# Self-attention of a decoder layer: reordered steps on every engine, ALiBi tables on VectorE and ScalarE

## The diff under test

The arithmetic is the same. What moves:

- In the loop over steps, the parts beside the scores stand at other steps. The output product of sequence b goes from steps 6 and 7 of b + 1 to steps 1 and 3 of b + 2 (the last one behind the loop), the transposes of its normalised heads from step 5 to step 7, the second transposes back from step 3 to step 5, and the copies that they read stand in steps 5 and 2 of ScalarE. The transposes of the normed x1 go three sequences behind. On TensorE several of these stand between the step's scores and its transposes of probabilities, not behind them.
- The query products are cut in four by head tile, their high and low parts too; G[0] and G[1] are given out in another order.
- The layer norm on GpSimd is cut in parts (centre, rstd, scale) at separate steps. The statistics of x that GpSimd waited for in step 0 (sequences 2 to 7) are taken for 2 and 3 ahead of the loop, and for 4 to 7 one at a time in steps 2, 3, 5 and 6; their part of x comes in two loads, not one. On VectorE all four low parts of wq now stand ahead of those of the queries.
- The eight gathers of the rope table, issued by GpSimd behind the loop, are issued in steps 0 and 1 of sequences 1 to 4.
- The bias tables: 12 of 32 heads on VectorE and 20 on GpSimd before; 16 on VectorE and 16 on ScalarE now.
- The split of wo is made in two halves during sequences 1 and 2, not whole in sequence 0, half of the low parts of ctx go to VectorE, and the mask's two instructions go from behind sequence 0 into sequence 7.

```diff
-BIAS_DVE = 12
+BIAS_DVE = 16
...
-            sp.dma_start(x[:, 2:SEQS, :], io["x"][2:SEQS].rearrange("b p d -> p b d")).then_inc(sem["x_rest"], 16)
+            sp.dma_start(x[:, 2:4, :], io["x"][2:4].rearrange("b p d -> p b d")).then_inc(sem["x_third"], 16)
+            sp.dma_start(x[:, 4:SEQS, :], io["x"][4:SEQS].rearrange("b p d -> p b d")).then_inc(sem["x_rest"], 16)
...
-            def xn_of(c):
-                pool.wait_ge(sem["rstd0"], 3)
+            def centre_x(c):
+                pool.wait_ge(sem["mv0"], c + 1)
                 pool.wait_ge(sem["xn_transposed"], c - 1)
                 nc.gpsimd.tensor_tensor(xn[:, c % 2], x[:, c, :], mv0[:, c, 0:1].to_broadcast([P, DM]), ALU.subtract).then_inc(sem["xn_centred"], 1)
+
+            def scale_x(c):
+                pool.wait_ge(sem["rstd0"], 3 if c < 4 else 4)
                 pool.wait_ge(sem["xn_centred"], c - 1)
                 nc.gpsimd.tensor_tensor(xn[:, c % 2], xn[:, c % 2], rstd0[:, 1, c:c + 1].to_broadcast([P, DM]), ALU.mult).then_inc(sem["xn"], 1)
...
-            pool.wait_ge(sem["rel_loaded"], 16)
-            for h in range(BIAS_DVE, HEADS):
-                nc.gpsimd.tensor_scalar(bias[:, h, :], rel[:], slopes[h], None, ALU.mult).then_inc(sem["bias"], 1)
-                if h == 16:
-                    pool.wait_ge(sem["head_of_row_loaded"], 16)
-                    keys_by_head(0)
+            pool.wait_ge(sem["head_of_row_loaded"], 16)
+            keys_by_head(0, 0)
+            keys_by_head(0, 1)
+            rstd_of_x(2, 4, 3)
+            centre_x(2)
+            scale_x(2)
             for b in range(SEQS):
                 for s in range(STEPS):
+                    if s == 4 and b < SEQS - 1:
+                        keys_by_head(b + 1, 0)
+                    if s == 7 and 2 <= b:
+                        rstd_of_x1(b - 2)
                     below_max(STEPS * b + s)
                     if b == 0 and s == 0:
-                        rstd_of_x(2, SEQS, 3)
-                    if s == 0 and b < SEQS - 1:
-                        keys_by_head(b + 1)
-                    if s == 2 and 2 <= b:
-                        hs_of(b - 2)
-                    if b == 0 and s < 2:
-                        xn_of(2 + s)
-                    if b in (1, 3) and s in (4, 6):
-                        xn_of(b + 3 + (s == 6))
-                    if b in (5, 6) and s in (4, 6):
-                        ctx_low(2 * (b - 5) + (s == 6))
-                    if b == SEQS - 1 and s in (2, 3, 5, 6):
-                        i = (2, 3, 5, 6).index(s)
+                        centre_x(3)
+                    if b == 0 and s == 1:
+                        scale_x(3)
+                    if b == 0 and s == 7:
+                        rstd_of_x(4, SEQS, 4)
+                    if b in (1, 3):
+                        if s == 2:
+                            centre_x(b + 3)
+                        if s == 4:
+                            scale_x(b + 3)
+                        if s == 6:
+                            centre_x(b + 4)
+                    if b in (2, 4) and s == 2:
+                        scale_x(b + 3)
+                    if s == 5 and b < SEQS - 1:
+                        keys_by_head(b + 1, 1)
+                    if s == 6 and 2 <= b:
+                        centre_x1(b - 2)
+                    if s == 7 and 2 <= b:
+                        scale_x1(b - 2)
+                    if 1 <= b <= HALF and s < 2:
+                        i = 2 * (b - 1) + s
+                        if i == 0:
+                            pool.wait_ge(sem["pos_loaded"], 16)
+                            pool.wait_ge(sem["wq1_low"], 4)
+                        nc.gpsimd.indirect_dma_start(
+                            tables(i), None, io["rope"], bass.IndirectOffsetOnAxis(ap=pos[:, i:i + 1].bitcast(mybir.dt.uint32), axis=0),
+                        ).then_inc(sem["tables_loaded"], 16)
+                    if b in (5, 6) and s == 2:
+                        ctx_low(2 * (b - 5))
+                    if b == SEQS - 1 and 2 <= s < 6:
+                        i = s - 2
                         piece_low(nc, pool, m, sem, i % SLOTS, i, m["wqkv_hl"][:, FIRST_PIECES[i]])
-            pool.wait_ge(sem["pos_loaded"], 16)
-            pool.wait_ge(sem["wq1_low"], 4)
-            for b in range(SEQS):
-                nc.gpsimd.indirect_dma_start(
-                    tables(b), None, io["rope"], bass.IndirectOffsetOnAxis(ap=pos[:, b:b + 1].bitcast(mybir.dt.uint32), axis=0),
-                ).then_inc(sem["tables_loaded"], 16)
...
+            def bias_of(first, last):
+
+                for h in range(first, last):
+                    nc.vector.tensor_scalar(bias[:, h, :], rel[:], slopes[h], None, ALU.mult).then_inc(sem["bias"], 1)
+
             dve.wait_ge(sem["rel_loaded"], 16)
-            for h in range(BIAS_DVE):
-                nc.vector.tensor_scalar(bias[:, h, :], rel[:], slopes[h], None, ALU.mult).then_inc(sem["bias_dve"], 1)
+            bias_of(0, 4)
 
             def wq_low(u, h):
                 dve.wait_ge(sem["wq1_high"], 2 * u + h + 1)
                 nc.vector.tensor_tensor(wq[:, 1, 2 * h:2 * h + 2, 2 * u * P:2 * (u + 1) * P], wq_rows[h][:, :, 2 * u * P:2 * (u + 1) * P],
                                         wq[:, 0, 2 * h:2 * h + 2, 2 * u * P:2 * (u + 1) * P].bitcast(F32), ALU.subtract).then_inc(sem["wq1_low"], 1)
 
-            wq_low(0, 0)
-            wq_low(0, 1)
+            for u in range(2):
+                for h in range(2):
+                    wq_low(u, h)
+            dve.wait_ge(sem["x_third"], 16)
+            stats_of_x(2)
+            stats_of_x(3)
             kv_low(0)
-            q_low(0, 0, G[1])
-            wq_low(1, 0)
-            wq_low(1, 1)
+            bias_of(4, BIAS_DVE)
+            q_low(0, 0, 0, G[1])
+            q_low(0, 0, 1, G[1])
...
-                    if b == 0 and s == 0:
-                        q_low(0, 1, G[0])
-                        dve.wait_ge(sem["x_rest"], 16)
-                        for c in (2, 3, 4):
-                            stats_of_x(c)
-                    if b == 0 and s == 1:
-                        for c in (5, 6, 7):
-                            stats_of_x(c)
-                    if b == 0 and s == 2:
-                        dve.wait_ge(sem["wo1_high"], 1)
-                        nc.vector.tensor_tensor(wo[:, 1], wo_rows, wo[:, 0].bitcast(F32), ALU.subtract).then_inc(sem["wo1_low"], 1)
-                    if s == 0 and b >= 2:
-                        add_output(b - 2)
+                    elif s == 3:
+                        hs_low(b - 3)
+                    if b == 0:
+                        if s == 0:
+                            q_low(0, 1, 0, G[0])
+                        if s == 1:
+                            q_low(0, 1, 1, G[0])
+                        if s in (2, 3, 5, 6):
+                            dve.wait_ge(sem["x_rest"], 16)
+                            stats_of_x(4 + (2, 3, 5, 6).index(s))
...
                     if s == 1 and b >= 1:
                         normalise(b - 1, 0)
-                    if s == 1 and 2 <= b < SEQS:
-                        stats_of_x1(b - 2)
-                    if s == 4 and b >= 1:
+                    if s == 3 and b >= 2:
+                        add_output(b - 2)
+                    if s == 5 and b >= 1:
                         normalise(b - 1, 1)
-                    if s == 4 and 2 <= b < SEQS:
-                        hs_low(b - 2)
-                    if s == 6 and b >= 1:
+                    if s == 7 and b >= 1:
                         attn_low(b - 1)
...
+            act.wait_ge(sem["rel_loaded"], 16)
+            for h in range(BIAS_DVE, HEADS):
+                nc.scalar.activation(bias[:, h, :], rel[:], ACT.Copy, scale=slopes[h]).then_inc(sem["bias_act"], 1)
+                if h == BIAS_DVE + 7:
                     k_high(0)
-            q_high(0, 0, G[1])
-            q_high(0, 1, G[0])
+            for u in range(2):
+                for r in range(2):
+                    q_high(0, u, r, G[1 - u])
...
-                    if s == 7 and scores:
-                        copy_out(b, 0)
-                    if s == 3 and b >= 1:
+                        nc.scalar.copy(wo[:, 0, 2 * s:2 * s + 2], wo_rows[:, 2 * s:2 * s + 2]).then_inc(sem["wo1_high"], 1)
+                    if s == 2 and b >= 1:
                         copy_out(b - 1, 1)
-                    if s == 5 and b >= 1:
+                    if s == 6 and b >= 1:
                         attn_high(b - 1)
...
+                    if s == 5 and scores:
+                        copy_out(b, 0)
...
+                    if s == 0 and b >= 1:
+                        out_back(b - 1, 0)
+                    if s == 1 and b >= 2:
+                        if b >= SEQS - 1:
+                            pe.wait_ge(sem["x1"], b - 2)
+                        elif b % 2 == 1:
+                            pe.wait_ge(sem["kv_copied"], b // 2 + 2)
```

(162 more changed lines are left out.)

94 lines of the change are left out of this document (45 added, 49 removed).

## The program it belongs to

```python
def attn(hidden_states, Wq, Wkv, Wo):          # 32 heads of 16, one shared key and value head, ALiBi
    q = (hidden_states @ Wq).reshape(b, s, 32, 16)
    kv = hidden_states @ Wkv
    k, v = kv[..., :16], kv[..., 16:]
    scores = jnp.einsum('bqhd,bkd->bhqk', q, k) * 16 ** -0.5
    bias = slopes[:, None, None] * (pos[None, None, :] - pos[None, :, None])
    scores = jnp.where(causal, scores + bias, -jnp.inf)
    attn = jax.nn.softmax(scores, axis=-1)
    out = jnp.einsum('bhqk,bkd->bqhd', attn, v).reshape(b, s, h)
    return out @ Wo

x = x + attn(layernorm(x), L0_attn_Wq, L0_attn_Wkv, L0_attn_Wo)
x = x + xattn(layernorm(x), ctx, ctx, pos, mask, Wq, Wk, Wv, Wo)   # 32 heads of 128, 8 key heads, rope
x = x + ffn(layernorm(x), W_gate, W_up, W_down)                   # silu(gate) * up, then down
```

## Where the time went without the edit

| | before |
|---|---|
| median of 3 runs | 1059.59 us (1057.03 to 1060.97) |
| profiled execution | 1061.48 us, span 1059.7 us |
| TensorE (PE) busy | 970.2 us, 92% |
| VectorE (DVE) busy | 608.1 us, 57% |
| GpSimd (POOL) busy | 451.7 us, 43% |
| ScalarE (ACT) busy | 397.1 us, 37% |
| granted TensorE clock, mean | 0.959 |

### One profiled run, no edit

One profiled execution on the slowest core, in us unless ns is written; L12 is line 12 of the kernel. 1 busy time (PEld: TensorE's weight loads), 2 busy tenths in 40 slices (PEclk: granted clock), 3 DMA queues, 4 the chain that ended last, 5 costly groups with the idle time before them and its releaser, 6 DMA issues. The chain is left out here.

```text
span 1059.7 us, 15457 instructions
## 1 busy us (share of the span) xinstructions
PE 970.2 (92%) x5240; PEld 794.1 (75%) x5240; DVE 608.1 (57%) x1008; ACT 397.1 (37%) x1046; POOL 451.7 (43%) x429
## 2 busy tenths in 40 slices
PE   5487887777699999999999999999999989999998
PEld 5365666555588888888888888888888768888787
DVE  4565555555377667666676766676667683333201
ACT  2254434445225334353353343443433544333200
POOL 5555454566438246265264453552642422222100
PEclk9698989888899999999999999999999999999999
DMA  5010000102202012021021020120200102222001
GB/s 183 3 39 1 1 1 1 40 3 59 90 1 82 18 31 61 10 59 40 0 69 30 10 79 10 30 69 0 69 20 1 30 11 60 79 69 66 17 30 40
DMA packets 50953, 40.07 MB, mean 38 GB/s; under 512 B 4096, under 2 KB 42112, under 8 KB 50912
## 3 DMA queue, kind: packets, MB, share of 16 engines
q1 hardware_dynamic: 50528, 38.48, 12.2%
q0 software_dynamic: 384, 1.05, 0.3%
HBM read 37.43 MB, written 2.10 MB: 37 GB/s over the span
## 5 line engine op out<-in xcount | busy, mean ns | idle before, releaser
L698 PE MATMUL bank<-hsT_hl,cross_wqkv_hl 128*128 128x512 f32 x768 | 187.6, 394 | 0.0
L698 PE MATMUL bank<-cross_wo_hl,cross_outT_hl 128*128 128x512 f32 x768 | 186.7, 391 | 1.1 <-POOL cross_wo_hl L692 0.6
L698 PEld LDWEIGHTS bank<-cross_wo_hl,cross_outT_hl 128*128 128x128 f32 x768 | 142.9, 188 | 31.6 <-POOL cross_wo_hl L692 1.7
L698 PEld LDWEIGHTS bank<-hsT_hl,cross_wqkv_hl 128*128 128x128 f32 x768 | 141.9, 188 | 28.4
L872 POOL TENSOR_TENSOR cross_qT<-rotated,rotated_other_half 128x512 f32<-128x512 f32 x64 | 82.7, 1293 | 158.9 <-DVE rotated_other_half L914 158.5
L1012 ACT ACTIVATE cross_scores<-cross_scores,cross_negmax 128x128 f32<-128x128 f32 x256 | 99.8, 391 | 127.5 <-DVE cross_negmax L950 127.5
L698 PE MATMUL bank<-hsT_hl,ff_gate_upT_hl 128*128 128x512 f32 (+1 forms) x528 | 122.9, 395 | 2.7 <-DVE ff_gate_upT_hl L1214 2.7
L698 PEld LDWEIGHTS bank<-hsT_hl,ff_gate_upT_hl 128*128 128x128 f32 (+1 forms) x528 | 99.3, 188 | 25.5 <-DVE ff_gate_upT_hl L1214 3.1
L194 POOL TENSOR_TENSOR self_scores<-self_scores,self_negmax 128x512 f32<-128x512 f32 x64 | 68.9, 1076 | 98.8 <-DVE self_negmax L344 98.6
L698 PE MATMUL bank<-ctxT_hl,cross_wqkv_hl 128*128 128x512 f32 x384 | 94.3, 394 | 1.1 <-PEq L79 1.1
L912 DVE TENSOR_TENSOR rotated<-bank,cosT 128x512 f32<-128x512 f32 x80 | 55.2, 690 | 69.2 <-PE bank L698 68.6
(11 more groups left out here) (132 smaller groups left out, 1587.1 us busy)
## 6 DMA issues: line engine op xcount, KB each, us to landing
staged_rows<-in_wq SPq DMA_DIRECT2D x32, 256.0 KB, 2.8
staged_rows<-in_wo SPq DMA_DIRECT2D x32, 256.0 KB, 2.6
staged_rows<-in_wg SPq DMA_DIRECT2D x10, 256.0 KB, 2.8
staged_rows<-in_wu SPq DMA_DIRECT2D x10, 256.0 KB, 2.8
staged_rows<-in_wd SPq DMA_DIRECT2D x10, 256.0 KB, 2.7
staged_rows<-in_ctx SPq DMA_DIRECT2D x4, 512.0 KB, 3.9
staged_rows<-in_wk SPq DMA_DIRECT2D x8, 256.0 KB, 3.0
staged_rows<-in_wv SPq DMA_DIRECT2D x8, 256.0 KB, 3.1
```

Of the source, the lines that this page charges most:

```text
L698: i = nc.tensor.matmul(out, stationary[:, a], moving[:, b], start=(first and k == 0), stop=(last and k == 2))
```

## Measured

The edit saved 7.9% of the run time.

| | before | after |
|---|---|---|
| median | 1058.31 us (1056.57 to 1060.97, 4 runs) | 975.36 us (974.58 to 975.61, 4 runs) |
| ratio | | 0.9213 (95% interval 0.919 to 0.9236) |
| profiled execution, span | 1061.48 us, 1059.7 us | 975.51 us, 973.7 us |
| TensorE busy | 970.2 us, 92% | 943.3 us, 97% |
| granted clock, mean | 0.959 | 0.995 |

The account below looks back on a forecast made before the run. Self-attention, 0 to 284 us, was taken as bound by TensorE's list, held up by waits. Terms 14 + 4 + 24 + 4 + 3 = 49 us off 1059.6 gave 1011 us, range 988 to 1032 us.

Parts of the forecast that it names:

- The terms for waits: Self-attention: waits of TensorE that go, 14 and 4 us at the start, 24 in the middle, 4 at the end.
- the term for the clock: Self-attention: with gaps closed some matmuls run at the upper clock level, counted at 3 us.
- Steps with little beside the scores will still wait, so 24 of 34 us: Middle of self-attention: waits before output product and transposes back shrink, but the equally long softmax chain still holds some steps.
- the two largest waits: Middle of self-attention: 19.5 us before the output product and 14.8 us before the transposes back; 24 of 34 counted.
- danger: Self-attention, part of the slower case: parts placed between scores and transposes delay the probabilities; slower had chance 0.04.
- 14 were counted for the statistics: Start: TensorE's 15.4 us stand, behind statistics of six sequences ahead of GpSimd's norm, goes; 14 us counted.
- 4 were counted for the wait for wq's low part: Start: the 4.1 us wait goes, as VectorE makes that part before the query parts; 4 us counted.
- 4 for 12.5: End of self-attention: the 5.9 us for the gathers go, the pushed output product takes back some 2; 4 counted.
- the way to a slower kernel: Self-attention: delayed probabilities and new hold-ups on VectorE and GpSimd lists, about 1066 us; held unlikely, slower 0.04.
- What the pushed output product of sequence 6 takes back: End of self-attention: that product moves towards the tail, beside the last one of 3.8 us, costing some 2 us.
- the 1066: Time in us of the slower case: each of eight sequences loses 6 us more than start and end give.

## Looking back

### Why the prediction was wrong

The direction was right, and so was the kind of gain (waits of TensorE that go); the size was too small, 49 us for 83. The terms for waits came to 46 us where TensorE's idle time fell by 59.1, and the term for the clock was 3 us where the busy time fell by 26.9. The main cause of the measured 83 us is that TensorE no longer stands still in self-attention, and that it then also keeps its upper clock level: over the whole kernel its idle time fell by 59.1 us and the busy time of the same 5240 matmuls by 26.9 us, while the mean granted clock rose from 0.959 to 0.995.

- **"The clock gives 3 us" failed.** The forecast saw 0.73 at the start and 0.90 in the steady part and let some matmuls run at the upper level; it didn't ask what all the work takes at 1.00: in sequences 1 to 6, 1040 matmuls took 138.6 us at 0.88 before, and 1045 take 121.2 us at 1.00 after. Over the kernel the term is 27 us, not 3. That idling is what costs the clock was shown on the kernel before: with 126 needless products put ahead of some of its waits and no part moved, the clock of these sequences rose from 0.88 to 0.94, and the kernel took 1049.8 us instead of 1059.3. The tail of the kernel before shows it in one place: the granted clock was 0.50 from 275 to 279 us, behind the 5.9 us wait for the gathers, and 0.68 in the next 2.5 us, and the last output product took 3.78 us; in the kernel after it took 3.00 us at 1.00. By the Trainium skill (TensorE: Matmul & The Clock Gate, Part 1: The HAM clock gate), the array is held at 1.2 GHz by default and activity releases it to 2.4 GHz. The traces agree: the 0.50 stands behind an idle stretch and the 1.00 where TensorE was busy 27.5 of 32.3 us.
- **"Steps with little beside the scores will still wait, so 24 of 34 us" failed.** In sequences 1 to 6 TensorE's idle time went from 35.2 to 4.1 us, so the waits went almost whole. The chain through VectorE, GpSimd and ScalarE is as long as before, as forecast, but TensorE hardly waits for it: 2.4 us for exponentials and 1.5 us for copies of probabilities are left. Over all of self-attention the two largest waits fell from 34.3 us to 1.5, while the waits for that chain rose by 3.9 us, where the forecast had left 10 of the 34. With the clock, sequences 1 to 6 gave 48.5 us where 24 to 27 were counted.
- **The distance between the transposed heads and the output product is the largest single part, as thought.** With the transposes, the high part, the low part and the product put back into neighbouring places, the kernel took 1001.4 us instead of 975.4. Some 17.5 us of waits came back, but the time rose by 26.0: the clock fell to 0.94 in sequences 1 to 6 and 0.88 behind them, and the matmuls of both stretches took 11.7 us more.
- **The distance between ScalarE's copy and the transposes back counted for less.** Put back, together with the place of those transposes in their step, it cost 9.9 us (985.2 us), with 5.0 us of waits for the copy and the clock of sequences 1 to 6 unchanged at 1.00; before the change the same wait was 14.8 us. A wait's size in a kernel that stands still elsewhere isn't what it costs in one that doesn't.
- **Where a part lies inside a step was not in the sum.** The forecast named it only as a danger: parts between scores and transposes might delay the probabilities. They help. With TensorE's other parts moved behind the product with the values, in the same steps and with the other engines' lists unchanged, the kernel took 983.5 us, 8.2 more.
- **The start was right in kind, and part of its size may be luck.** Sequence 0 gained 15.2 us where 14 were counted for the statistics. With the statistics back in the first two steps the kernel took 986.0 us, 10.7 more, and sequence 0 alone 9.7 more; the other 5.5 us that it gained weren't isolated. Up to the first bias addition 8.4 us went where 4 were counted for the wait for wq's low part. That wait of 4.1 us went, but 5.0 us of the 8.4 are TensorE's busy time: the query products took 9.9 us in two pieces (5.47 and 4.39) before and 6.00 in one piece after. Two kernels that share this start word for word took 7.54 and 8.09 us for them, so that some 2 us of the gain may be a good start of the traced run.
- **The tail was mis-sized, 4 for 12.5.** Its idle time fell by 10.5 us and its busy time by 2.0; besides the 5.9 us for the gathers it held 4.9 us of the waits for ScalarE's copy and for the heads, which the forecast counted with the middle. With the gathers back behind the loop the kernel took 987.6 us, 12.2 more; in the traced run, 9.5 more, the tail alone grew by 10.1: 7.8 of wait, and 2.3 of busy time at a clock of 0.88. What the pushed output product of sequence 6 takes back, 2 us by the forecast, wasn't measured by itself.
- **The price of the way to a slower kernel doesn't follow from its words.** 6 us lost in each of eight sequences, against 22 gained at start and end, come to some 1086 us; the 1066 is 6 us in all. The forecast of 1011 us doesn't rest on it.
- **Cross-attention and feed-forward kept their time, as forecast,** 776.0 and 774.5 us. The cost of the gathers' issues in the loop and of the tables on ScalarE is hidden, as forecast: they take about 1 us each on GpSimd and 0.30 us each on ScalarE, and no wait of TensorE names either.

The five parts that were put back one at a time (the output product, the copies, the place inside the step, the statistics, the gathers) cost 67.0 us in all of the 83; they were not put back together, and waits and clock act on each other, so the sum is no exact account, and the rest is only what no run isolated. The new start of the query products and the bias tables on ScalarE are among it and were not tried alone.

The Trainium skill (Perfetto Trace Analysis, Optimization Strategy) advises to find the gaps on the engine in question and to make the dependencies behind them start sooner. The traces agree: the largest wait in the list, 19.5 us for the low part of the heads, was also the dearest to put back, 26.0 us.

### What to carry to other kernels

Put a step or more between a producer on one engine and its consumer on another where lists run in order, beginning with the waits that the waits view has at the top. When the granted clock of the stretch is below 1.00, count a removed wait at more than its length: add the difference between the busy time of the same matmuls at that clock and at 1.00, read from a stretch that has it. And spread the parts that TensorE does beside a chain over its steps, with the other engines' lists in the same order.

### What the runs showed of the hardware

- Waits of TensorE cost its clock in some kernels and not in others. In sequences 1 to 6, with its other parts behind the product with the values, it waited 10.5 us in 21 places, 1.0 at most, and with the copies right ahead of the transposes back 9.5 us in twelve places, 1.7 at most; both ran at a granted clock of 1.00. With the output product right behind its transposes it waited 15.3 us in ten places, 2.9 at most, and the clock was 0.94. These runs don't tell the length of the single waits from their sum.
- A wait of the same length isn't always followed by the lower level. With the output product right behind its transposes, four waits of 2.19 us for the low part were followed by products of 2.24, 1.63, 2.90 and 1.69 us, six matmuls each, which take 1.66 us elsewhere.
- The start differs between kernels that share it word for word: the 48 matmuls of the first query products took 6.00 us in the kernel after and 7.54 in the one with the gathers put back, with the first bias addition at 21.7 and at 23.4 us.

```profile
14.05 6.00 PE L753 MATMUL bank<-hsT_hl,ctxT_hl 128*128 128x256 f32 x48
```

```profile
15.36 7.54 PE L751 MATMUL bank<-hsT_hl,ctxT_hl 128*128 128x256 f32 x48
```

The granted clock reads 1.00 over the first 24 us in both, so here the length of the matmuls shows more than the clock's row. A difference of 2 us between two of these kernels can be that alone.
- More matmuls in less time: 126 needless ones made the kernel before 0.9% faster.
